# A graph network on one core: ScalarE weights all eight batches of a chunk in 27 alternating tiles

## The chip, the core and the metric

The kernel runs on one core of a Trainium2 chip. The metric is device time in microseconds, from the start to the end of one launch. The core's engines work side by side and meet at semaphores: TensorE (PE in the profile, PEld for its weight loads), VectorE (DVE), ScalarE (ACT), GpSimd (POOL), and SyncE (SP), which here issues most transfers.

## What is computed

Two graph layers over 12500 nodes of 64 features and 400000 edges that are sorted by target. The work around the change belongs to the first one. Each edge gets K = 3 Gaussian weights from its three attributes; the features of its source node are weighted by each, and the 3 x 64 values are summed over the edges of each target node, beside a count of the edges:

```python
gauss = jnp.exp(jnp.sum(-0.5 * diff * diff / (EPS + sigma[None] ** 2), axis=-1))
xj = x[src] @ g
msg = jnp.einsum('eko,ek->eo', xj.reshape(E, K, OUT_DIM), gauss)
summed = jax.ops.segment_sum(msg, dst, num_segments=N_NODES)
```

The kernel sums first and multiplies by `g` afterwards. The second layer averages neighbours twice; the kernel does that with matrices of edge counts, which it makes in the same pass as the first layer's sums.

## The kernel before

**Tiles and chunks.** The edges are cut into 98 tiles of 4096 (32 batches of 128, one batch a column of the 128 partitions). A tile has U = 4 chunks of CB = 8 batches. For each chunk GpSimd gathers the 8 x 128 source rows by indirect transfers into `gath` (line 501), two tiles ahead. Then each batch is multiplied by its three weights into `wgath` (8 x 192 values a partition; two sides, taken in turn by the chunks). TensorE multiplies one-hot matrices of the targets, which VectorE makes (lines 1326 and 1329), with `wgath` and so sums over the edges (line 796, 8 matmuls in float32 that show as 16); where a chunk's targets span two tiles of 128 nodes, it does all this twice ("a chunk of two parts"). VectorE adds the sums to the node's totals (line 1249).

**Who weights.** ScalarE weights the first RB = 4 batches of a chunk, with one activation for each batch and kernel (line 548, 12 instructions of 64 elements); VectorE weights the other four with one multiplication of 4 x 3 x 64 elements (line 1312). TensorE waits for both, by `a_wg` and `a_wgd` (lines 787 and 789); GpSimd waits for both of two tiles before, ahead of the gathers into the same place (lines 496 and 498).

**Counts.** In between, a tile makes its matrix of edge counts in 16 units of two windows: VectorE makes one-hot operands, TensorE multiplies them (`unit`, lines 815 and 821) into one of three PSUM buffers, ScalarE copies the buffer to `stage` (line 587). TensorE's unit n waits for the copy of unit n - 3; the first unit of a tile waits for all copies of the tile before:

```python
            def evacuated(t, n):

                if n == 0:
                    pe.wait_ge(a_evac, t * NU + 2)
                elif n >= 3:
                    pe.wait_ge(a_evac, t * NU + n)
```

VectorE has four slots of operands for the units to come, and its first unit of an even tile waits for nearly all units of the tile before. After a tile's first units VectorE and TensorE also finish the tile before (`listed`: a further multiplication, line 768, an addition into `stage`, line 1460, which waits for that tile's copies, and its bound, line 1425), and SyncE then loads the indices of the tile three on.

**Order.** Every engine runs its own program in order. For a chunk u this is, on TensorE, units 4u and 4u + 1, the chunk u, units 4u + 2 and 4u + 3; on VectorE likewise, with `prepare` (lines 1304 to 1334) after unit 4u + 1. ScalarE's window u (`windows`, line 568) waits for the side of `wgath` and for the landed gather of chunk u + 1, and then has the copies of units 4u to 4u + 3; behind them stand the rows of chunk u + 1, of one, two, one and no batches (`ROWS`), that is 3, 6, 3 and 0 activations. The last window of a tile makes the rows of the next tile's first chunk.

**The alternating tiles.** Places q = 3 to 29 of the order alternate: odd places are merged tiles (`merged_counts`, lines 1380 to 1409), where a window's operand is one pair of comparisons on VectorE (lines 1396 and 1397); even places are tiles with two pairs a window (`tile_counts` with `pairs_w = 2`; `ones_at`, lines 1267 and 1269), where VectorE has about three times as much to do for a unit. In the even tiles ScalarE also makes copies for a later merged tile, in four blocks behind the copies of units 7 to 10 (`copied`, line 564).

Of the kernel before, what the change touches and what calls it, by code (L numbers as in the profile page):

```python
# [9 lines left out]
ALU = mybir.AluOpType  # L10
# [3 lines left out]
P = 128  # L14
D = 64
# [33 lines left out]
ROWS = (1, 2, 1, 0)  # L49
RB = sum(ROWS)  # L50


# [11 lines left out]
def gnn_kernel(nc, x, src, dst, attr, g, mu, sigma, root_w, bias, w_self1, w_neigh1, b1,  # L64
# [18 lines left out]
    with ExitStack() as ctx:  # L83
# [427 lines left out]
        def _(act):  # L511
# [30 lines left out]

            def rows(s, u, v):

                for b in range(sum(ROWS[:v]), sum(ROWS[:v + 1])):
                    bb = u * CB + b
                    for k in range(K):
                        ins = act.activation(wgath[:, u % 2, b, k * D:(k + 1) * D], gath[:, s, bb, :], ACT.Copy,  # L548
                                             scale=cols[:, s, 1 + k, bb:bb + 1])
                    if b == RB - 1:  # L550
                        ins.then_inc(a_wg, 1)
# [15 lines left out]

            def windows(i, s, last=False, merged=None, m=None):
                act.wait_ge(a_st[s], 16 * i + 1)
                act.sem_inc(s_tick[2], 1)  # L570
                for u in range(U):
                    ahead = u < U - 1 or not last
                    s2, u2 = (s, u + 1) if u < U - 1 else (1 - s, 0)
                    i2 = i if (u < U - 1 or s == 0) else i + 1
                    if ahead:

                        act.wait_ge(a_chunk, 2 * U * i + (U * s + u + 2))
                        act.sem_inc(s_tick[2], 1)
                        if u2 == 0:
                            act.wait_ge(a_col, 64 * i2 + (32 * s2 + 33))  # L580
                            act.sem_inc(s_tick[2], 1)
                        act.wait_ge(a_g[s2][u2], 16 * CB * (i2 + 1))
                        act.sem_inc(a_land, 1)
                    for jj in range(4):
                        j = 4 * u + jj
                        act.wait_ge(a_used, 2 * NU * i + (s * NU + j + RU + 1))
                        act.copy(stage[:, s, :, j * 2 * W:(j + 1) * 2 * W].rearrange("p h (w n) -> p w h n", w=2),  # L587
                                 pu[j % 3][:, :, 0:CW].rearrange("p w (h n) -> p w h n", n=W)).then_inc(a_evac, 1)
                        if ahead:
                            rows(s2, u2, jj)  # L590
                        if merged == "run" and j == NU - 4:
                            copied(m, 1 - s)
                        if merged == "parts" and 7 <= j < 11:
                            copied(m, 1 - s, j - 7)
# [8 lines left out]
            windows(0, 1)  # L603
            windows(1, 0, False, "parts", 0)
            with act.Fori(0, NI, 1) as i:
                windows(i + 1, 1)
                windows(i + 2, 0, False, "parts", i + 1)
            windows(QC // 2 - 1, 1)
            with act.Fori(0, (QM - QC) // 2 - 1, 1) as i:
# [388 lines left out]
        def _(dve):  # L998
# [304 lines left out]

            def prepare(t, s, u):

                dve.wait_ge(a_land, U * t + (u + 1))
                dve.sem_inc(s_tick[3], 1)
                dve.wait_ge(a_chunk, U * t + (u + 1))
                dve.sem_inc(s_tick[3], 1)
                n, side = CB - RB, u % 2  # L1310
                here = cols[:, bass.ds(s, 1), :, u * CB:(u + 1) * CB].rearrange("p o f b -> p (o f) b")
                V.tensor_tensor(wgath[:, side, RB:CB, 0:K * D].rearrange("p b (k d) -> p b k d", d=D),  # L1312
                                gath[:, bass.ds(s, 1), u * CB + RB:(u + 1) * CB, :].rearrange("p o b d -> p (o b) d")[:, :, None, :]
                                .broadcast_to([P, n, K, D]),
                                here[:, 1:1 + K, RB:CB].rearrange("p k b -> p b k")[:, :, :, None].broadcast_to([P, n, K, D]),
                                ALU.mult).then_inc(a_wgd, 1)
                first = part_of(words[T_CHUNK + u], 0, P, 0, NT - 1)
# [61 lines left out]

            def merged_counts(q, t, s=None, behind=2, following=None):  # L1380

# [6 lines left out]
                for u in range(U):  # L1388
                    for n in range(u * NU // U, (u + 1) * NU // U):
# [13 lines left out]
                        if n % (NU // U) == 1:  # L1403
                            prepare(q, s, u)
                        if following is not None:
# [58 lines left out]

            def tile_counts(q, t, pairs_w, late=True, s=None, following=None):
                other = slot_of(q + 1) if s is None else 1 - s
# [5 lines left out]
                for u in range(U):  # L1472
                    for n in range(u * NU // U, (u + 1) * NU // U):
# [17 lines left out]
                        if n % (NU // U) == 1:  # L1491
                            prepare(q, s, u)
                        if following is not None:
# [11 lines left out]
            with dve.Fori(0, NI, 1) as i:  # L1505
                merged_counts(i * 2 + (DT + 1), i + TM, s=1)
                tile_counts(i * 2 + (DT + 2), i + (DT + 1), 2, s=0, following=(i + (TM + 1), i + 1))
            merged_counts(QC - 1, TM + NI, s=1)
            with dve.Fori(0, QM - QC, 1) as i:
# [245 lines left out]
```

## Time and profile before

| | |
|---|---|
| median of three runs | 7294.69 us (7290.93 to 7294.84) |
| profiled execution | 7286.43 us, span 7284.6 us |
| VectorE busy | 4358.9 us, 60% |
| ScalarE busy | 2702.6 us, 37% |
| TensorE matmul busy | 4935.3 us, 68% |
| GpSimd busy | 3429.5 us, 47% |
| line 548, ScalarE's rows | 4704 instructions, 1254.8 us |
| line 587, ScalarE's copies | 1568 instructions, 1259.8 us |

All times are in microseconds from the start of the span. Busy time of an engine overlaps with that of others, and neighbouring instructions of one engine overlap a little, so that the distance from one start to the next is shorter than the duration shown. A timeline merges neighbours of one kind (x3, x6). What stands in brackets is the time in which the engine was idle before the instruction, and what it was that let it go on.

### The profile page before, as it was taken

What the parts mean: (1) busy time and instruction counts of PE and PEld (TensorE: products, weight loads), DVE (VectorE), ACT (ScalarE), POOL (GpSimd) and SP (SyncE); (2) the same over time, 40 slices, a digit from 0 to 9 for tenths busy, and PEclk for the clock granted to TensorE, in tenths of its full rate; (3) what the DMA queues carried; (4) which work ended last, traced back from release to release, by engine and by line L of the source; (5) the groups of instructions that cost most, each with busy time, mean ns of one, the idle gap of its engine ahead of it and who ended that gap; (6) DMA issues with size and microseconds to landing.
All of it is one profiled execution on the core that took longest, in us unless ns stands there. A gap on an engine that the chain in (4) does not pass through costs nothing.

```text
span 7284.6 us, 142374 instructions
## 1 busy us (share of the span) xinstructions
PE 4935.3 (68%) x35195; PEld 3953.5 (54%) x35196; DVE 4358.9 (60%) x15089; ACT 2702.6 (37%) x8317; POOL 3429.5 (47%) x3146
## 2 busy tenths in 40 slices
PE   1566565656655666666665555565645999999999
PEld 1223343434433444444444444444435999999999
DVE  5667887788777777777766666666634222222222
ACT  3113554445444455544555555556511000000000
POOL 5013666667666677777777777777700000000000
PEclk5557888888887788888878888888855999999999
DMA  3001222222222232223233333322322999999998
GB/s 75 29 24 49 76 94 93 74 76 94 92 74 73 93 95 93 94 76 94 94 95 95 95 95 95 95 89 88 90 64 85 381 382 381 382 367 386 386 385 341
DMA packets 258223, 1081.28 MB, mean 148 GB/s; under 512 B 140102, under 2 KB 144230, under 8 KB 194406
## 3 DMA queue, kind: packets, MB, share of 16 engines
q1 hardware_dynamic: 142806, 968.66, 34.2%
q0 software_dynamic: 100352, 102.96, 7.8%
q10 hardware_dynamic: 14902, 8.11, 0.5%
q14 instruction: 137, 1.12, 0.0%
q8 instruction: 26, 0.43, 0.0%
HBM read 751.67 MB, written 327.81 MB: 148 GB/s over the span
## 4 chain that ended last, share of the span: by engine, by line
PE 38%; DVE 19%; issue 14%; POOL 12%; DVEq 11%; ACT 3%; DMA 2%; SPq 0%; ACTq 0%; POOLq 0%
PE pw L969 22%; POOL rE L501 12%; PE pw L796 8%; DVE rE L1269 5%; PE pw L821 3%; DVEq L1478 3%; DVEq L1302 2%; DVE rE L1329 2%; DVE rE L1267 2%; PE pw L768 2%; DMA rE<-in_x,idx 1%; DVE rE L1397 1%; PE pw L936 1%; DVEq L1254 1%; ACT rE L548 1%
## 5 line engine op out<-in xcount | busy, mean ns | idle before, releaser
L501 POOL DMA_INDIRECT rE<-in_x,idx x3136 | 3427.3, 1093 | 1851.6 <-issue 1807.7
L796 PE MATMUL pw<-rE 128*128 128x193 f32 x7824 | 1678.6, 375 | 860.9 <-DVE rE L1329 819.7
L587 ACT CAST rB<-pw 128x792 bf16<-128x792 f32 x1568 | 1259.8, 814 | 2531.1 <-PE pw L821 1108.2
L796 PEld LDWEIGHTS pw<-rE 128*128 128x128 f32 x7824 | 1532.0, 221 | 1064.0 <-DVE rE L1329 993.6
L548 ACT ACTIVATE rE<-rE,cols 128x64 f32<-128x64 f32 x4704 | 1254.8, 344 | 9.4 <-DMA tab<-tab_d 9.4
L821 PE MATMUL pw<-rE 128*128 128x396 f16 x3840 | 790.9, 352 | 482.3 <-DVE rE L1269 428.0
L1269 DVE TENSOR_SCALAR rE<-iperm,gr 128x392 f16<-128x392 f16 x3840 | 1054.2, 315 | 0.0
L821 PEld LDWEIGHTS pw<-rE 128*128 128x128 f16 x3840 | 363.6, 102 | 850.6 <-DVE rE L1269 540.2
L969 PE MATMUL pw<-rE,rA 128*128 128x192 bf16 x9604 | 809.8, 246 | 0.1
L969 PE MATMUL pw<-rB,rA 128*128 128x192 bf16 x9604 | 809.7, 246 | 0.1
L969 PEld LDWEIGHTS pw<-rE,rA 128*128 128x128 bf16 x9604 | 789.9, 98 | 1.5
L969 PEld LDWEIGHTS pw<-rB,rA 128*128 128x128 bf16 x9604 | 789.8, 98 | 1.5 <-issue 0.2
L815 PE MATMUL pw<-rE 128*128 128x396 f16 x1600 | 384.0, 359 | 395.8 <-ACT rB L587 253.4
L665 ACT COPY gcol<-pw 128x128 f32<-128x128 f32 x196 | 52.2, 266 | 1491.5 <-PE pw L977 1490.4
L1329 DVE TENSOR_TENSOR rE<-iota,local 128x1024 f32<-128x1024 f32 x489 | 593.2, 1213 | 0.0
L1267 DVE TENSOR_TENSOR rE<-iota,lr 128x256 f16<-128x256 f16 x1920 | 542.7, 283 | 53.6 <-PE pw L815 16.1
L1397 DVE TENSOR_SCALAR rE<-iperm,wf 128x392 f16<-128x392 f16 x1600 | 538.9, 337 | 0.0
L1396 DVE TENSOR_SCALAR rE<-iota_h,wf 128x128 f16<-128x128 f16 x1600 | 401.9, 251 | 202.4 <-issue 177.5
L768 PE MATMUL pw<-rE 128*128 x822 | 310.8, 484 | 217.6 <-DVE rE L1262 125.4
L815 PEld LDWEIGHTS pw<-rE 128*128 128x128 f16 x1600 | 137.3, 100 | 579.3 <-issue 279.8
L1249 DVE TENSOR_TENSOR rA<-pw,rA 128x193 f32 x491 | 173.3, 353 | 400.9 <-PE pw L796 395.9
L1312 DVE TENSOR_TENSOR rE<-rE,cols 128x768 f32 (+1 forms) x392 | 371.9, 949 | 58.0 <-DVE wbase L1420 37.0
(257 smaller groups left out, 2618.8 us busy)
## 6 DMA issues: line engine op xcount, KB each, us to landing
rA<-count SPq DMA_DIRECT2D x392, 1568.0 KB, 8.4
count<-rB SPq DMA_DIRECT2D x98, 3136.0 KB
rE<-in_x,idx POOLq DMA_INDIRECT x3136
cols<-cols_d SPq DMA_DIRECT2D x98, 64.0 KB
cols_d<-rA SPq DMA_DIRECT2D x3, 1568.0 KB, 6.7
rA<-in_edge_attr ACTq DMA_DIRECT2D x1, 4608.0 KB
out<-gcol ACTq DMA_DIRECT2D x97, 32.0 KB, 5.9
count<-rB SPq DMA_DIRECT2D x8, 224.0 KB, 2.0
```

What stands on the lines that cost most here:

```text
L501: pool.indirect_dma_start(out=gath[:, s, u * CB + b, :], out_offset=None, in_=x, in_offset=bass.IndirectOffsetOnAxis(ap=idx[:, s, u * CB + ...
L548: ins = act.activation(wgath[:, u % 2, b, k * D:(k + 1) * D], gath[:, s, bb, :], ACT.Copy, scale=cols[:, s, 1 + k, bb:bb + 1])
L587: act.copy(stage[:, s, :, j * 2 * W:(j + 1) * 2 * W].rearrange("p h (w n) -> p w h n", w=2), pu[j % 3][:, :, 0:CW].rearrange("p w (h n) -> ...
L768: ins = pe.matmul(bank[:, 0:CW], lo1h[:, bass.ds(r, 1), :, b].rearrange("p o c -> p (o c)"), comp[:, bass.ds(r, 1), b, :].rearrange("p o c ...
L796: ins = pe.matmul(sums[side][:, 0:AW], onehot[:, side, bb, :], wgath[:, side, bb, :], start=(bb == 0), stop=(bb == CB - 1))
L815: ins = pe.matmul(pu[n % 3][:, w, 0:CW], lo_flat[:, r, w, :], comp[:, r, w, :], start=True, stop=True)
L821: ins = pe.matmul(pu[n % 3][:, w, 0:CW], lo1h[:, r, :, b], comp[:, r, b, :], start=(p == b == 0), stop=(p == pairs_w - 1 and b == 1))
L969: ins = pe.matmul(pb[s][:, 0:TW], ring[:, s, hi, :], table[:, hi].rearrange("p c d -> p (c d)"), start=False, stop=False, skip_group_check ...
L1267: V.tensor_tensor(lo1h[:, r], iota_2[:], lr[:, None, bass.ds(even, 2)].broadcast_to([P, P, 2]), ALU.is_equal)
L1269: ins = V.tensor_scalar(comp[:, r, h, 0:GW], iperm[:], float(GW * j), gr[:, bass.ds(at + h, 1)], ALU.add, ALU.is_equal)
L1329: V.tensor_tensor(onehot[:, side], iota[:, None, :].broadcast_to([P, CB, P]), local[:, :, None].broadcast_to([P, CB, P]), ALU.is_equal).th ...
L1397: ins = V.tensor_scalar(comp[:, r, w, 0:GW], iperm[:], parts[:, 0, j:j + 1], None, ALU.is_equal)
```

## The change

In the alternating tiles ScalarE weights all eight batches of each chunk: two batches, six activations, behind each of a window's four copies (`ROWS_ALL`). The semaphore `a_wg` is raised after the last of them, thus behind the fourth copy and no longer behind the third. VectorE's multiplication is left out there, with its two waits; VectorE only raises `a_wgd`. The other tiles keep the old split. The window before the stage makes the first chunk of its first tile in the new way, and the last window of the stage makes the next tile's first chunk in the old way.

```diff
@@ -48,6 +48,7 @@
 ROWS = (1, 2, 1, 0)
 RB = sum(ROWS)
+ROWS_ALL = (2, 2, 2, 2)
...
@@ -540,14 +541,14 @@
-            def rows(s, u, v):
+            def rows(s, u, v, split=ROWS):
 
-                for b in range(sum(ROWS[:v]), sum(ROWS[:v + 1])):
+                for b in range(sum(split[:v]), sum(split[:v + 1])):
                     bb = u * CB + b
                     for k in range(K):
                         ins = act.activation(wgath[:, u % 2, b, k * D:(k + 1) * D], gath[:, s, bb, :], ACT.Copy,
                                              scale=cols[:, s, 1 + k, bb:bb + 1])
-                    if b == RB - 1:
+                    if b == sum(split) - 1:
                         ins.then_inc(a_wg, 1)
...
-            def windows(i, s, last=False, merged=None, m=None):
+            def windows(i, s, last=False, merged=None, m=None, here=ROWS, following=ROWS):
...
                         if ahead:
-                            rows(s2, u2, jj)
+                            rows(s2, u2, jj, here if u2 else following)
...
-            windows(1, 0, False, "parts", 0)
+            windows(1, 0, False, "parts", 0, ROWS, ROWS_ALL)
             with act.Fori(0, NI, 1) as i:
-                windows(i + 1, 1)
-                windows(i + 2, 0, False, "parts", i + 1)
-            windows(QC // 2 - 1, 1)
+                windows(i + 1, 1, here=ROWS_ALL, following=ROWS_ALL)
+                windows(i + 2, 0, False, "parts", i + 1, ROWS_ALL, ROWS_ALL)
+            windows(QC // 2 - 1, 1, here=ROWS_ALL)
...
-            def prepare(t, s, u):
-
-                dve.wait_ge(a_land, U * t + (u + 1))
-                dve.sem_inc(s_tick[3], 1)
-                dve.wait_ge(a_chunk, U * t + (u + 1))
-                dve.sem_inc(s_tick[3], 1)
+            def prepare(t, s, u, on_act=False):
+
                 n, side = CB - RB, u % 2
                 here = cols[:, bass.ds(s, 1), :, u * CB:(u + 1) * CB].rearrange("p o f b -> p (o f) b")
-                V.tensor_tensor(wgath[:, side, RB:CB, 0:K * D].rearrange("p b (k d) -> p b k d", d=D),
...
+                if on_act:
+                    dve.sem_inc(a_wgd, 1)
+                else:
+                    dve.wait_ge(a_land, U * t + (u + 1))
+                    dve.sem_inc(s_tick[3], 1)
+                    dve.wait_ge(a_chunk, U * t + (u + 1))
+                    dve.sem_inc(s_tick[3], 1)
+                    V.tensor_tensor(wgath[:, side, RB:CB, 0:K * D].rearrange("p b (k d) -> p b k d", d=D),
...
             with dve.Fori(0, NI, 1) as i:
-                merged_counts(i * 2 + (DT + 1), i + TM, s=1)
-                tile_counts(i * 2 + (DT + 2), i + (DT + 1), 2, s=0, following=(i + (TM + 1), i + 1))
-            merged_counts(QC - 1, TM + NI, s=1)
+                merged_counts(i * 2 + (DT + 1), i + TM, s=1, on_act=True)
+                tile_counts(i * 2 + (DT + 2), i + (DT + 1), 2, s=0, following=(i + (TM + 1), i + 1), on_act=True)
+            merged_counts(QC - 1, TM + NI, s=1, on_act=True)
```

## Rows read from the trace of the kernel before

**Rows 1.** Busy us by stretch: PE, PEld, DVE, ACT, POOL; PEclk, DMA, GB/s.

```profile
680.00:2087.00 1407.00, 853.33 (x4224) 567.23 (x4225) 1130.19 (x4216) 688.97 (x2138) 936.88 (x853) 0.87 0.27 84
```

**Rows 2.** Groups by line, 680 to 2087 us: | busy us, mean ns.

```profile
L1312 DVE TENSOR_TENSOR rE<-rE,cols 128x768 f32<-128x768 f32 x108 | 102.3, 947 | 6.4 <-DVE wbase L1420 6.4
```

**Rows 3.** VectorE's timeline, even tile: start, duration (us), line, [idle before, releaser].

```profile
1406.89 0.55 DVE L1269 TENSOR_SCALAR rE<-iperm,gr 128x392 f16<-128x392 f16 x2
1407.36 0.95 DVE L1312 TENSOR_TENSOR rE<-rE,cols 128x768 f32<-128x768 f32 x1
1408.23 0.22 DVE L1326 TENSOR_SCALAR local<-cols,tile 128x8 f32<-128x8 f32 x1
...
1410.20 0.46 DVE L1326 TENSOR_SCALAR local<-cols,tile 128x8 f32<-128x8 f32 x1 [0.35 <-DVE rE L1329]
```

**Rows 4.** Timelines, even tile: TensorE's chunks 2 and 3, ScalarE's merge copies.

```profile
878.58 2.89 PE L796 MATMUL pw<-rE 128*128 128x193 f32 x16 [0.87 <-DVE rE L1329]
...
891.61 2.89 PE L796 MATMUL pw<-rE 128*128 128x193 f32 x16 [0.87 <-DVE rE L1329]
...
875.14 1.33 ACT L564 COPY sca<-gm 128x2 f32 x8 [1.90 <-issue]
...
878.04 0.83 ACT L564 COPY sca<-gm 128x2 f32 x8
```

**Rows 5.** Timeline of ScalarE, odd tile of 1429 us.

```profile
1441.67 0.82 ACT L587 CAST rB<-pw 128x792 bf16<-128x792 f32 x1 [7.29 <-PE pw L815]
1442.39 0.82 ACT L548 ACTIVATE rE<-rE,cols 128x64 f32<-128x64 f32 x3
1443.12 1.52 ACT L587 CAST rB<-pw 128x792 bf16<-128x792 f32 x2
...
1445.95 1.55 ACT L548 ACTIVATE rE<-rE,cols 128x64 f32<-128x64 f32 x6
1447.40 0.81 ACT L587 CAST rB<-pw 128x792 bf16<-128x792 f32 x1
```

**Rows 6.** Timeline of TensorE, same odd tile: chunks 1 and 2.

```profile
1443.73 2.89 PE L796 MATMUL pw<-rE 128*128 128x193 f32 x16 [0.60 <-ACT rE L548]
...
1449.45 2.89 PE L796 MATMUL pw<-rE 128*128 128x193 f32 x16 [0.61 <-ACT rE L548]
```

**Rows 7.** Timelines, odd tile of 804 us: third, seventh copy; chunk 1; next tile.

```profile
816.55 0.82 ACT L587 CAST rB<-pw 128x792 bf16<-128x792 f32 x1 [7.74 <-PE pw L815]
...
826.47 0.82 ACT L587 CAST rB<-pw 128x792 bf16<-128x792 f32 x1 [4.08 <-PE pw L815]
...
818.61 2.89 PE L796 MATMUL pw<-rE 128*128 128x193 f32 x16 [0.60 <-ACT rE L548]
...
841.40 1.72 PE L821 MATMUL pw<-rE 128*128 128x396 f16 x8 [2.87 <-DVE rE L1269]
```

**Rows 8.** Timelines, two odd tiles: third copy; first unit of the next tile.

```profile
1128.69 0.82 ACT L587 CAST rB<-pw 128x792 bf16<-128x792 f32 x1 [12.01 <-PE pw L815]
...
1148.93 2.04 PE L821 MATMUL pw<-rE 128*128 128x396 f16 x8 [2.97 <-DVE rE L1269]
...
1333.40 0.82 ACT L587 CAST rB<-pw 128x792 bf16<-128x792 f32 x1 [12.11 <-PE pw L815]
...
1358.15 2.82 PE L821 MATMUL pw<-rE 128*128 128x396 f16 x8 [2.87 <-DVE rE L1269]
```

**Rows 9.** Timeline of VectorE, odd tile, chunk 0.

```profile
808.86 0.96 DVE L1312 TENSOR_TENSOR rE<-rE,cols 128x768 f32<-128x768 f32 x1 [0.46 <-DVE wbase L1420]
```

**Rows 10.** TensorE after idle time (timeline); busy us as in rows 1.

```profile
898.78 1.52 PE L821 MATMUL pw<-rE 128*128 128x396 f16 x8 [2.92 <-DVE rE L1269]
...
811.40 4.78 PE L796 MATMUL pw<-rE 128*128 128x193 f32 x16 [4.46 <-DVE rE L1329]
...
811.00:816.00 5.00, 4.59 (x16) 4.55 (x17) 5.00 (x21) 0.00 (x0) 3.09 (x3) 0.57 0.95 401
```

**Rows 11.** Timeline of GpSimd: first gather of a tile.

```profile
914.86 1.20 POOL L501 DMA_INDIRECT rE<-in_x,idx  x1 [10.78 <-issue]
```

More of the change, by code:

```diff
@@ L1302, in words_of @@
                 dve.load(words, tab[0:1, bass.ds(s * TW_, T_X + 2)])
-            def prepare(t, s, u):
-                dve.wait_ge(a_land, U * t + (u + 1))
-                dve.sem_inc(s_tick[3], 1)
-                dve.wait_ge(a_chunk, U * t + (u + 1))
-                dve.sem_inc(s_tick[3], 1)
+            def prepare(t, s, u, on_act=False):
                 n, side = CB - RB, u % 2
                 here = cols[:, bass.ds(s, 1), :, u * CB:(u + 1) * CB].rearrange("p o f b -> p (o f) b")
-                V.tensor_tensor(wgath[:, side, RB:CB, 0:K * D].rearrange("p b (k d) -> p b k d", d=D),
[L1313 to L1316, printed above, removed]
+                if on_act:
[6 more added lines that the diff above has]
+                    V.tensor_tensor(wgath[:, side, RB:CB, 0:K * D].rearrange("p b (k d) -> p b k d", d=D),
+                                    gath[:, bass.ds(s, 1), u * CB + RB:(u + 1) * CB, :].rearrange("p o b d -> p (o b) d")[:, :, None, :]
+                                    .broadcast_to([P, n, K, D]),
+                                    here[:, 1:1 + K, RB:CB].rearrange("p k b -> p b k")[:, :, :, None].broadcast_to([P, n, K, D]),
+                                    ALU.mult).then_inc(a_wgd, 1)
                 first = part_of(words[T_CHUNK + u], 0, P, 0, NT - 1)
@@ L1378, in merge, with merged_counts @@
                 merge_step(m, 8)
-            def merged_counts(q, t, s=None, behind=2, following=None):
+            def merged_counts(q, t, s=None, behind=2, following=None, on_act=False):
                 other = slot_of(q + 1) if s is None else 1 - s
@@ L1403, in merged_counts @@
                         if n % (NU // U) == 1:
-                            prepare(q, s, u)
+                            prepare(q, s, u, on_act)
                         if following is not None:
@@ L1463, in listed, with tile_counts @@
                 bound_of(t, s)
-            def tile_counts(q, t, pairs_w, late=True, s=None, following=None):
+            def tile_counts(q, t, pairs_w, late=True, s=None, following=None, on_act=False):
                 other = slot_of(q + 1) if s is None else 1 - s
@@ L1491, in tile_counts @@
                         if n % (NU // U) == 1:
-                            prepare(q, s, u)
+                            prepare(q, s, u, on_act)
                         if following is not None:
```

## Prediction, made before the changed kernel was run

> **What bounds the kernel now.** The change touches 27 of the 98 tiles, those that run from 680 to 2087 us, so I read that stage and not the whole span. The busy times by stretch come first [rows 1]: in these 1407 us VectorE works 1130 us (80%), ScalarE 689 us (49%). That looks like room on ScalarE, but it is a mean over two kinds of tile that take turns: 14 merged tiles (q = 3, 5, ... 29; "odd" below) and 13 two-pair tiles (q = 4, 6, ... 28; "even"). The groups by line give the count [rows 2]: 108 multiplications of VectorE (4 chunks in each of 27 tiles; 128x768, so four batches by three kernels of 64).
>
> Next the timeline of an even tile on VectorE [rows 3]: instructions follow each other without idle time, and the multiplication holds the engine for 0.87 us from its start to the next one's. TensorE's chunks in that tile kind come 13.0 us apart [rows 4]. VectorE sets the pace here.
>
> Then an odd tile. On ScalarE [rows 5] copies and rows stand back to back: a copy takes 0.72 us from start to start, three rows 0.73, six rows 1.45. On TensorE [rows 6] chunks start 5.72 us apart, and what ends the wait before them is L548, ScalarE's rows. Four copies and twelve rows are 4 x 0.71 + 12 x 0.242 = 5.7 us, the same number: with chunks of one part ScalarE has no idle time between the copy at 1441.67 and the last chunk. So in one tile kind the work is taken off the engine that paces it, and in the other it is put on the engine that paces it.
>
> **The change part by part.** *VectorE's multiplication, even tiles.* Four are taken out of each, 4 x 0.87 = 3.5 us if all is regained. The engine's own register work then lies open; where it does so today, at the second part of a chunk, it costs 0.35 us [rows 3]. So 0.52 to 0.87 us a chunk; I take 0.75, since before the multiplication no idle time shows although two waits and two semaphore steps stood there. 13 x 4 x 0.75 = **-39 us** (-27 to -45). The two waits that go with it (for the gather and for the side of wgath) pass to ScalarE, which has them already ahead of its window's copies.
>
> *Does ScalarE fit into the even tiles?* Its window there becomes 4 copies (2.9 us) and 24 rows (24 x 0.242 = 5.8 us), and in one window three blocks of the merge's copies (0.83 us each), 11.2 us, or 11.9 us in the one that holds the 1.9 us of loading registers and 1.33 us of copies [rows 4], against a chunk distance of 13.0 - 0.8 = 12.2 us. It fits with little over. The last row now comes after the fourth copy instead of the third, and TensorE wants it two units (some 5 of the 13.0 us) after that copy's own unit; copy and rows need 0.7 + 1.45 us. Cost nil; if that cover went (a window over 12.2 us) it would be the difference, under 1 us a chunk.
>
> *Rows on ScalarE, odd tiles.* Now six rows stand behind each copy, so a window is 4 x (0.71 + 1.44) = 8.6 us instead of 5.7. I follow the tile that starts at 804 us [rows 7], whose second chunk has two parts. Its third copy starts at 816.55. The rows for chunk 1 end after copy, rows, copy, rows: 0.71 + 1.44 + 0.71 + 1.55 = 4.41 us later, at 820.96, where now three rows behind that copy do. Chunk 1 starts 0.5 us behind (today 818.61). A chunk of two parts lets the next copy start 7.86 us after the chunk (818.61 to 826.47), so at 829.3; two copies with their rows later, at 833.7, the rows for chunk 2 are done. Chunk 2 has one part and is hidden: its copy could start 0.5 + 2.89 + about 0.4 (the unit ahead of the copy, an estimate) = 3.8 us after the rows, ScalarE gets there after 4.3. The rows for chunk 3 are done 8.6 us on, at 842.35. Three copies with rows and the fourth copy take 3 x 2.15 + 0.82 = 7.3 us: 849.6. The even tile's first unit waits for that last copy (line 804), so it starts at 849.75; today it starts at 841.40. That is 8.35 us. The two ends among the other tiles [rows 8], worked in the same way: two parts in chunk 0 (1128.69 + 4.41 + 8.62 + 8.62 + 7.28 = 1157.6, against 1148.93) 8.8 us; two parts in chunks 0 and 3 (1333.40 + 4.41 + 2 x 8.62 + 8.36 + 2.97 = 1366.4, against 1358.15) 8.35 us. With 8.5 us for 14 tiles **+119 us**. What follows is not cushioned: the even tile's whole chain on VectorE hangs on that first unit and on the late windows behind it.
>
> The Trainium skill says under "Rules for kernel authors" of ScalarE: Activation LUTs that a multiplication belongs on VectorE and not on ScalarE. The trace agrees for this shape: twelve activations of 64 elements (12 x 0.242 = 2.9 us) replace one instruction of 0.87 us.
>
> *VectorE's multiplication, odd tiles.* It only matters for chunk 0, which TensorE awaits from VectorE. There 0.46 us of idle time and 0.87 us of work stand today [rows 9]; some of the idle time stays. -0.5 to -1.3 us, I take -0.8: 14 x 0.8 = **-11 us**. For the later chunks ScalarE comes last, and the gain is nothing.
>
> *TensorE's clock.* In the odd tiles TensorE will stand idle for about 3.4 us before each of chunks 1 to 3 (from the unit that follows the third copy to 0.5 us behind the rows). The rows [rows 10] show full clock after a gap of 2.92 us (eight matmuls in 1.52 us) and half clock after one of 2.87 us in another tile ([rows 8], 2.82 us), and after 4.46 us a chunk of 4.78 us instead of 2.89, at a granted clock of 0.57, which is mostly the lower level, 1.2 GHz. So the new gap stands between. If the clock holds, the cost is nil. If it falls each time, a chunk takes 1.9 us more, of which 0.5 is hidden where it has one part: 2 x 1.4 + 1.9 = 4.7 us a tile. A gap of 3.4 us is nearer to 2.9 us, where both happen, than to 4.5: half, 2.4 us, 14 x 2.4 = **+34 us** (0 to +66).
>
> *Gathers.* GpSimd waits for ScalarE's rows of two tiles before, which now come 3 to 9 us later. It has 10.8 us of idle time in each pair of tiles ahead of the first gather [rows 11], and the pair gets longer, not shorter. Nil; without that cover the same few microseconds a pair. SyncE's queue is moved past nothing: its loads wait for lists and bounds, which move with the tile.
>
> **The sum.** -39 + 119 - 11 + 34 = +103 us. The profiled execution took 7286.43 us (span 7284.6), 8.3 us or 0.11% under the median of 7294.69. On its own time the sum gives 7389 us, on the median 7398 us, which I predict: 1.4% slower. About 0.2% is what a measurement of this kernel can tell from no change.
>
> **The rivals.** *The clock holds.* Speaks for it: gaps of 2.9 us with full clock afterwards in most pairs. The sum without its clock term is +69: 7364 us; with the other terms at their lower ends (-45 + 14 x (8.35 - 1.3)) +53: 7348 us.
>
> *The clock falls before every chunk.* -39 + 119 - 11 + 66 = +135: 7430 us; with -27 instead of -39 and nothing of the 11 but 7, 7446.
>
> *ScalarE has room, and the change gains.* By occupancy VectorE is the engine to relieve, and ScalarE, idle half of the stage, the one to give to. The mechanism would be that ScalarE's further rows in the odd tiles lie in its waits, as those behind the first two copies of a tile do (7.3 us of idle time there [rows 5]); then each odd tile gains its 0.8 and each even one 3.0 to 3.5 us: 7294.7 - 11 - 39 to 45 = 7239 to 7245 us. It decides from the point where four copies and 24 rows take less than 5.7 us, a row thus under (5.7 - 2.9)/24 = 0.12 us. The rows show 0.242. Against it, then, by a factor of two; what is left is that the odd tiles are less bound than the three I worked out. The Trainium skill has this as its advice in Perfetto Trace Analysis, "Optimizing Scalar/DVE Operations": where DVE is saturated, giving some work to Scalar may make sense. The trace bears it out for the even tiles and not for the odd ones.
>
> *The two kinds balance, or the edit does little.* If the rows' lateness were worth only 3 us an odd tile, for instance because the first unit of the even tile were not held by the last copy, 14 x (3 - 0.8) - 39 = -8 us: 7287 us, within 0.2%. Line 804 speaks against it.
>
> **How the numbers follow.** Forecast, the clock falls in part (7370 to 7425): 0.55. Clock holds (7345 to 7370): 0.22. Clock falls always (7425 to 7446): 0.12. Together slower 0.89, with 0.01 for a slower case that I have not seen: 0.90. Balanced: 0.05. ScalarE has room: 0.05. The range of 8 in 10 runs from 7345, the lower end of the second case, to 7435, a little way into the third.
>
> **What would show it.** Right: in odd tiles ScalarE without idle time from the third copy on, chunks 1 to 3 on TensorE 8.6 us or more apart, "ACT L548" or "ACT L587" as what ends its waits, the first unit of the even tile 8 to 13 us later after the tile's start; in even tiles chunks 12.2 to 12.5 us apart and still "DVE L1269". Durations of chunks 1 to 3 (2.9 or 4.3 to 4.8 us) tell the clock's part. Wrong: chunks of odd tiles still under 6 us apart, or even tiles that wait for ScalarE or for a gather.

## The result: 2.7% slower, beyond the range

The changed kernel takes 7491.47 us (median, 7488.24 to 7495.46), the kernel before 7292.56 us beside it: a ratio of 1.0275 [1.0264, 1.0286], about 199 us more. The forecast was 7398 us, 7345 to 7435. Its direction holds, its size does not: half of the loss was not in the sum.

Three stretches share it, in one profiled execution of each kernel. They are cut at VectorE's first copy for a tile: the alternating stage (q = 3 to 29), the one-pair stage (q = 30 to 61, whose code the change does not touch), and the tail (q = 62 to 97, untouched too). First the busy times by stretch of the kernel before (columns as in [rows 1]), in that order:

```profile
679.90:2086.30 1406.40, 852.67 (x4220) 566.60 (x4221) 1129.75 (x4214) 688.27 (x2135) 936.58 (x852) 0.87 0.27 84
2086.30:3639.00 1552.70, 972.10 (x4614) 689.52 (x4612) 1165.96 (x4043) 755.35 (x2085) 1101.23 (x992) 0.82 0.28 89
3639.00:5254.20 1615.20, 959.75 (x4375) 730.15 (x4375) 1043.44 (x3496) 940.95 (x3363) 1177.63 (x1116) 0.82 0.30 94
```

The same stretches of the changed kernel:

```profile
680.10:2251.00 1570.90, 958.61 (x4209) 656.45 (x4209) 1042.60 (x4106) 989.01 (x3416) 904.27 (x859) 0.81 0.24 75
2251.00:3897.70 1646.70, 991.18 (x4623) 702.05 (x4623) 1178.67 (x4043) 758.00 (x2094) 1078.47 (x1023) 0.80 0.27 85
3897.70:5467.00 1569.30, 956.49 (x4375) 725.23 (x4375) 1049.46 (x3496) 938.27 (x3364) 1136.06 (x1090) 0.82 0.31 96
```

So +164.5 us in the stage that was changed, +94 us in a stage that was not, and -46 us in another that was not; together 212.6, and the profiled spans (7284.6 and 7496.5 us) differ by 211.9. In the first stretch VectorE gave up 87 us, ScalarE took on 301, and the granted clock went from 0.87 to 0.81.

What answers to [rows 2]: VectorE's multiplication is gone from the stage, and ScalarE's rows have doubled. Groups by line, 680 to 2251 us, changed kernel (line numbers shift by 1 to 4):

```profile
L549 ACT ACTIVATE rE<-rE,cols 128x64 f32<-128x64 f32 x2571 | 661.8, 342 | 0.0
L797 PE MATMUL pw<-rE 128*128 128x193 f32 x2000 | 479.4, 407 | 233.5 <-ACT rE L549 142.3 <-DVE rE L1333 90.8
```

Of TensorE's chunks the same view before the change (680 to 2087 us):

```profile
L796 PE MATMUL pw<-rE 128*128 128x193 f32 x2015 | 398.5, 354 | 163.0 <-DVE rE L1329 154.2 <-ACT rE L548 8.6
```

They now wait 142.3 us for ScalarE's rows, against 8.6 us before, and a mean matmul of theirs takes 407 ns against 354. Both are to be seen in one odd tile. ScalarE's timeline there, which answers to [rows 5]:

```profile
854.37 0.82 ACT L588 CAST rB<-pw 128x792 bf16<-128x792 f32 x1 [1.16 <-PE pw L816]
855.08 1.54 ACT L549 ACTIVATE rE<-rE,cols 128x64 f32<-128x64 f32 x6
856.52 0.80 ACT L588 CAST rB<-pw 128x792 bf16<-128x792 f32 x1
857.22 1.54 ACT L549 ACTIVATE rE<-rE,cols 128x64 f32<-128x64 f32 x6
858.66 0.80 ACT L588 CAST rB<-pw 128x792 bf16<-128x792 f32 x1
```

From the first of these copies on, copies and rows stand back to back, six rows 1.44 us from start to start, as the prediction had them. TensorE in the same tile, chunks 1 to 3 and the next tile's first unit, which answers to [rows 6] and [rows 7]:

```profile
835.29 4.26 PE L797 MATMUL pw<-rE 128*128 128x193 f32 x16 [3.49 <-ACT rE L549]
...
849.43 4.56 PE L797 MATMUL pw<-rE 128*128 128x193 f32 x16 [3.46 <-ACT rE L549]
...
859.28 4.35 PE L797 MATMUL pw<-rE 128*128 128x193 f32 x16 [3.46 <-ACT rE L549]
...
867.38 2.82 PE L822 MATMUL pw<-rE 128*128 128x396 f16 x8 [2.87 <-DVE rE L1270]
```

The waits of 3.46 us were forecast (3.4). Behind every one of the three the sums take 4.3 to 4.6 us, not 2.89. The tile is no exception: the 14 odd tiles have 42 such waits, of 3.46 to 3.54 us, and behind all 42 the sums take 4.2 to 5.5 us. The granted clock in two of these stretches (columns as in [rows 1]):

```profile
849.50:854.00 4.50, 4.50 (x18) 4.36 (x19) 1.56 (x4) 3.70 (x14) 3.28 (x3) 0.62 0.08 13
859.30:863.60 4.30, 4.30 (x17) 4.10 (x18) 0.00 (x0) 3.75 (x14) 3.08 (x5) 0.64 0.14 23
```

Means of 0.62 and 0.64 are mostly the lower level, 1.2 GHz. The higher one, 2.4 GHz, is still granted when the sums begin, and the clock falls after they have begun. Shorter stretches of the second one:

```profile
859.30:860.50 1.20, 1.20 (x7) 1.20 (x8) 0.00 (x0) 1.20 (x6) 0.90 (x2) 1.00 0.16 27
860.50:861.50 1.00, 1.00 (x6) 1.00 (x5) 0.00 (x0) 1.00 (x3) 0.69 (x2) 0.51 0.09 14
```

The chain of the odd tile, from its first unit at 817.60 to 867.38, is 49.8 us long; before it was 37.15.

### The profile page after: what moved, and what is told of

Read it like the earlier page. It is cut to its first block, busy times and chain, and to the rows that moved or that the text cites. A ratio compares the mean times of both kernels' runs of the same rounds, so it can differ in the third digit from the quotient of the medians.

```text
span 7496.5 us, 143350 instructions
## 1 busy us (share of the span) xinstructions
PE 5059.5 (67%) x35195; PEld 4051.8 (54%) x35196; DVE 4289.3 (57%) x14981; ACT 3004.6 (40%) x9613; POOL 3318.9 (44%) x3146
## 3 DMA queue, kind: packets, MB, share of 16 engines
q14 instruction: 353, 2.89, 0.1%
## 4 chain that ended last, share of the span: by engine, by line
PE 45%; DVE 22%; DVEq 13%; issue 13%; ACT 6%; DMA 1%; ACTq 1%; SPq 0%
PE pw L970 21%; PE pw L797 14%; DVE rE L1270 5%; DVEq L1303 4%; DVE rE L1333 3%; ACT rE L549 3%; DVEq L1482 3%; PE pw L822 3%; DVE rE L1268 2%; PE pw L769 2%; PE pw L816 2%; DVE rE L1401 1%; ACT rB L588 1%; DVE rE L1400 1%; PE pw L937 1%
## 5 line engine op out<-in xcount | busy, mean ns | idle before, releaser
L502 POOL DMA_INDIRECT rE<-in_x,idx x3136 | 3316.7, 1058 | 2157.3 <-issue 1979.9
L797 PE MATMUL pw<-rE 128*128 128x193 f32 x7824 | 1768.8, 390 | 950.8 <-DVE rE L1333 778.3
L797 PEld LDWEIGHTS pw<-rE 128*128 128x128 f32 x7824 | 1617.4, 232 | 1150.3 <-DVE rE L1333 937.6
L549 ACT ACTIVATE rE<-rE,cols 128x64 f32<-128x64 f32 x6000 | 1577.0, 344 | 8.4 <-DMA tab<-tab_d 8.4
L822 PE MATMUL pw<-rE 128*128 128x396 f16 x3840 | 823.5, 364 | 542.6 <-DVE rE L1270 539.5
L816 PE MATMUL pw<-rE 128*128 128x396 f16 x1600 | 382.4, 357 | 332.4 <-DVE rE L1401 235.2
L1695 DVE TENSOR_TENSOR gcol<-pw,bias_t 128x64 f32<-128x64 f32 x98 | 22.0, 225 | 564.2 <-PE pw L983 564.1
```

The source lines that it names most:

```text
L502: pool.indirect_dma_start(out=gath[:, s, u * CB + b, :], out_offset=None, in_=x, in_offset=bass.IndirectOffsetOnAxis(ap=idx[:, s, u * CB + ...
L797: ins = pe.matmul(sums[side][:, 0:AW], onehot[:, side, bb, :], wgath[:, side, bb, :], start=(bb == 0), stop=(bb == CB - 1))
L816: ins = pe.matmul(pu[n % 3][:, w, 0:CW], lo_flat[:, r, w, :], comp[:, r, w, :], start=True, stop=True)
L822: ins = pe.matmul(pu[n % 3][:, w, 0:CW], lo1h[:, r, :, b], comp[:, r, b, :], start=(p == b == 0), stop=(p == pairs_w - 1 and b == 1))
```

## The experiments

### Is the one-pair stage's loss one of place?

The instruction queue carried more in the changed kernel. Its traffic in the one-pair stage (packets, MB, share), of the kernel before:

```profile
q14 instruction: 8, 0.07, 0.0%
```

of the changed kernel:

```profile
q14 instruction: 163, 1.34, 0.3%
```

At the head of each one-pair tile VectorE waits for nothing that the profile shows, and longer than before. VectorE's timeline at such a head, before:

```profile
2752.50 0.32 DVE L1346 COPY lr<-locol 128x40 bf16 x2 [4.99 <-issue]
```

and after the change:

```profile
2967.62 0.32 DVE L1350 COPY lr<-locol 128x40 bf16 x2 [7.38 <-issue]
```

Over the 32 heads of the stage this idle time grew from 107.7 to 186.7 us, 79 of the 94 us. In the stage that was changed the queue's packets rose as well (95 before, 156 after), but VectorE's idle time of this kind did not (105.8 and 102.6 us): more packets alone show no cost.

Theory: the alternating loop lost some of VectorE's instructions, so the next loop, its body unchanged at 346 instructions, starts 32 earlier in VectorE's stream (2579 instead of 2611), and at that place its instructions are loaded anew in every pass. Rival: the stage suffers from a state that the new split leaves behind. Padding tells them apart: in the changed kernel it takes the loop back to its place, in the kernel before it takes it away.

```diff
+            for _ in range(33):                      # 97 in the kernel before
+                dve.sem_inc(s_tick[3], 1)
             with dve.Fori(0, QM - QC, 1) as i:
                 tile_counts(i + QC, i + T4, 1)
```

> The changed kernel with 33 semaphore increments on VectorE ahead of its loop over the one-pair tiles, so that this loop starts at VectorE's instruction 2611, as before the change (2579 after it). Nothing else differs, and the increments take under 3 us once. Theory (the loop's place in the instruction stream decides whether it is loaded anew in every pass): the one-pair stage, 1552.4 us before and 1646.4 after, comes back to about 1552; the instruction queue's packets in it fall from 163 to about 8; the tail, 46 us shorter after, gets its 46 back; the total is 7491 - 94 + 46, about 7443. Rival (the one-pair stage is slow for something that the new split itself leaves behind, such as the state of the gathers or of the clock): the total stays at 7491, within 10 us.

Measured: 7445.7 us, ratio 1.0212 [1.0195, 1.0229]; one-pair stage 1556.1 us, tail 1615.4. The queue in the one-pair stage:

```profile
q14 instruction: 7, 0.06, 0.0%
```

> The kernel before with 97 such increments ahead of VectorE's loop over the one-pair tiles, which then starts at 2707: the place that it has after the change (2579) plus 128 instructions. No row is split anew. Theory of the loop's place, if what counts is the place within a block of 128 instructions: the one-pair stage goes from 1552 to about 1646, with some 160 packets of instructions in it where 8 stood, the tail gives 46 back, total about 7340. Rival (not the place): 7293 within 10 us. A middle value would say that the place counts, but not by blocks of 128.

Measured: 7335.13 us, 1.0067 [1.005, 1.0084]; one-pair stage 1637.7 us, tail 1569.3. The queue:

```profile
q14 instruction: 163, 1.34, 0.3%
```

Both come out as the theory has it, within 5 us of its totals. 46 us of the loss are thus no property of the new split: they go away with a pad that does nothing. Two more places:

> The kernel before with 32 semaphore increments ahead of VectorE's one-pair loop, which then starts at instruction 2642. Theory (the place within 128 instructions decides; slow at 2579 and 2707, fast at 2611): no forecast for this place from the theory alone, one-pair stage either 1552 us with about 8 packets of instructions in it, or about 1640 with about 160; values between would show a loop that is loaded in part. Rival (any other place than 2611 is slow): 1640.

> The kernel before with 64 semaphore increments ahead of VectorE's one-pair loop, which then starts at instruction 2674. As for the start at 2642: one-pair stage either 1552 us with about 8 packets, or about 1640 with about 160, or between. Rival (any other place than 2611 is slow): 1640.

Measured, in a single run each: 7346.2 and 7327.16 us, one-pair stages of 1659.3 and 1640.4 us with 164 and 163 packets. So 2579, 2642, 2674 and 2707 are slow and 2611 is fast. That the fast place is one modulo 128 instructions was not tried (only that the slow place recurs at plus 128); what makes 2611 good stays open.

### Who gives the tail's 46 us back?

The tail is 46 us shorter wherever the one-pair stage is slow. Its own loops stood 32 to 97 instructions away from their old place in those kernels, so place was a rival here too. Theory: GpSimd's gathers pace one-pair stage and tail together, and a slower one-pair stage lets them get ahead. The next kernel slows the one-pair stage and moves the loops behind it by no more than 9 instructions.

```diff
             with dve.Fori(0, QM - QC, 1) as i:
+                with dve.Fori(0, 12, 1):
+                    for _ in range(4):
+                        dve.sem_inc(s_tick[3], 1)
                 tile_counts(i + QC, i + T4, 1)
```

> The kernel before, with 48 semaphore increments on VectorE (a loop of 12 passes of 4) at the head of each one-pair tile: a delay in VectorE's stream without any other work; its loops stay within 9 instructions of their place. Theory (GpSimd's gathers set the time of one-pair stage and tail together: a slower one-pair stage lets them keep their lead, and the tail gives it back): if the delay adds about 3 us to each of 32 tiles, the one-pair stage takes up to 96 us more and the tail 40 to 46 us less, as after the change (1569 where 1615 stood). Rival (the tail was shorter after the change because its own loops stood in another place): the tail stays at 1615.

Measured: 7472.39 us, 1.0255 [1.0239, 1.027]. The delay was larger than meant: the one-pair stage took 1776.1 us, 223 more. The tail took 1568.6, 47 less, with its loops 9 instructions from their place and 7 instruction packets in the one-pair stage. The tail itself has 6 such packets in this kernel, in the one before and in the changed one, so its loops are not loaded anew in any of the three. The gathers by stretch tell why (length, GpSimd busy and count of line 501; clock, transfers). Of the kernel before, one-pair stage and tail:

```profile
2086.30:3639.00 1552.70, 1101.23 (x992) 0.82 0.28 89
3639.00:5254.20 1615.20, 1177.63 (x1116) 0.82 0.30 94
```

of the kernel with the slow head:

```profile
2091.20:3867.30 1776.10, 1114.28 (x1030) 0.78 0.25 78
3867.30:5435.90 1568.60, 1131.68 (x1087) 0.82 0.30 96
```

32 tiles need 32 x 32 = 1024 gathers. In the kernel before GpSimd issued 992 in that time, 32 or one whole tile fewer than were used up, and the tail had 1116 left; with a slow head it kept up (1030), as in the changed kernel (1023 in the one-pair stage and 1090 in the tail, where GpSimd has no other instructions). In the tail of the kernel before the gathers stand back to back (GpSimd's timeline):

```profile
4501.14 0.94 POOL L501 DMA_INDIRECT rE<-in_x,idx  x1 [0.30 <-issue]
4502.39 0.95 POOL L501 DMA_INDIRECT rE<-in_x,idx  x1 [0.30 <-issue]
4503.64 0.94 POOL L501 DMA_INDIRECT rE<-in_x,idx  x1 [0.30 <-issue]
```

At 1.25 us from start to start, the 31 to 38 gathers of lead with which the tail then starts are 39 to 48 us. Counted in the tail itself, 26 to 29 gathers fewer are left; it takes 1.44 to 1.45 us for each of its gathers in all three kernels, so these are 38 to 42 us of the 46 to 47. The tail gives back 46 to 47 us for a one-pair stage that is 94 us longer as for one that is 223 us longer, as a lead would that fills up and cannot grow.

### Why are the sums slow behind each wait?

Theory: the clock. Here TensorE multiplies zeros into unread columns while it waits for ScalarE's rows; the rows come no sooner.

```diff
                 many = part_of(words[u // 2], u % 2, P, NT)
+                if warm and u:      # merged tiles of the alternating stage
+                    pe.wait_ge(a_oh[u % 2], pe.snap(oh[u % 2], min_val=1, max_val=1 << 24) + 1)
+                    pe.matmul(sums[u % 2][:, 256:512], zero[:, 0:P], zero[:, 0:2 * P], start=True, stop=True)
+                    with pe.Fori(0, 5, 1):
+                        for _ in range(4):
+                            pe.matmul(sums[u % 2][:, 256:512], zero[:, 0:P], zero[:, 0:2 * P], start=True, stop=True)
                 pe.wait_ge(a_wg, U * t + (2 * U + u + 1))
```

> As e1_after_moved_loop, and TensorE multiplies zeros by zeros (21 matmuls of 256 columns, into a part of the sums' bank that nothing reads) while it waits for ScalarE's rows ahead of chunks 1 to 3 of the merged tiles; the output is the same. The waits themselves (3.46 us each) stay. Theory (the sums behind each wait are slow because the clock fell in it): chunks 1 to 3 go from 3.9 to 4.6 us to about 2.9, the following even tile's first unit from 2.82 to 1.72, so an odd tile and its successor take some 4 to 5 us less; 14 times that is 56 to 70 us below e1_after_moved_loop, about 7380 where that gives 7443. Rival (the sums are slow for another reason, such as ScalarE's and TensorE's use of the same memory): no difference to e1_after_moved_loop within 10 us, or slower where the zeros end later than the rows.

Measured: 7374.81 us, 1.0118 [1.0101, 1.0135], 70.9 us under the kernel with the loop in place alone. TensorE in an odd tile:

```profile
838.49 0.28 PE L790 MATMUL pw<-zero 128*128 128x256 bf16 x1 [0.28 <-DVE rE L1339]
838.60 2.35 PE L793 MATMUL pw<-zero 128*128 128x256 bf16 x20
841.71 2.89 PE L803 MATMUL pw<-rE 128*128 128x193 f32 x16 [0.76 <-ACT rE L549]
...
857.00 2.82 PE L828 MATMUL pw<-rE 128*128 128x396 f16 x8 [3.19 <-ACT rB L588]
```

Its granted clock in those sums:

```profile
841.80:844.50 2.70, 2.70 (x17) 2.63 (x18) 1.70 (x4) 2.70 (x11) 2.08 (x2) 1.00 0.07 12
```

The wait still ends with ScalarE's row, but the sums take 2.89 us at full clock. So idling cost the clock, and by the totals the clock cost 70.9 / 14 = 5.1 us an odd tile. The two traces put less of it there: an odd tile took 51.8 us, with the zeros 47.3 (means of 14, from its first unit on TensorE to the next tile's), so 4.5 us each or 63 us. The later stages, which the zeros do not touch, were 10 us shorter in that execution; among the kernels whose one-pair loop starts at 2611 that stage differs by up to 9 us and the tail by up to 7. The next tile's first unit stayed at 2.82 us, against what I expected: it has a gap of its own.

### The two halves of the change

> The new split in the two-pair (even) tiles alone; the merged (odd) tiles keep the old one; VectorE's one-pair loop starts at 2611 as before the change. Theory (VectorE sets the time of the even tiles, and each multiplication left out on the way to a chunk gives up to 0.87 us): with the clock undisturbed at the tile's start, two gains that were seen after the change and perhaps the two others: 13 x 1.74 to 13 x 3.0 us, 23 to 39 us below the kernel before, 7254 to 7270. Rival (what VectorE leaves out comes back as a wait for ScalarE, whose rows for an even tile's chunk 0 are made in the merged tile's last four units, 12 rows more there): 7293 or slower, up to 13 x 2.9 us = 38 us.

```diff
-            windows(1, 0, False, "parts", 0, ROWS, ROWS_ALL)
+            windows(1, 0, False, "parts", 0, ROWS, ROWS)
             with act.Fori(0, NI, 1) as i:
-                windows(i + 1, 1, here=ROWS_ALL, following=ROWS_ALL)
-                windows(i + 2, 0, False, "parts", i + 1, ROWS_ALL, ROWS_ALL)
-            windows(QC // 2 - 1, 1, here=ROWS_ALL)
+                windows(i + 1, 1, here=ROWS, following=ROWS_ALL)
+                windows(i + 2, 0, False, "parts", i + 1, ROWS_ALL, ROWS)
+            windows(QC // 2 - 1, 1, here=ROWS)
...
-                merged_counts(i * 2 + (DT + 1), i + TM, s=1, on_act=True)
+                merged_counts(i * 2 + (DT + 1), i + TM, s=1)
```

(13 increments keep the one-pair loop at 2611.) Measured: 7267.6 us, 0.9969 [0.9958, 0.9981]: faster than before, by 22 us. The gain that the theory saw is there, a little under its 23 us, and so is the rival's wait. TensorE's chunks 0 to 3 of one even tile, before:

```profile
1056.62 3.29 PE L796 MATMUL pw<-rE 128*128 128x193 f32 x16
1069.63 2.89 PE L796 MATMUL pw<-rE 128*128 128x193 f32 x16 [0.88 <-DVE rE L1329]
...
1083.60 2.89 PE L796 MATMUL pw<-rE 128*128 128x193 f32 x16 [0.87 <-DVE rE L1329]
1096.66 2.89 PE L796 MATMUL pw<-rE 128*128 128x193 f32 x16 [0.88 <-DVE rE L1329]
```

and with the new split in even tiles alone:

```profile
1053.96 2.83 PE L797 MATMUL pw<-rE 128*128 128x193 f32 x16
1065.70 2.89 PE L797 MATMUL pw<-rE 128*128 128x193 f32 x16
...
1078.81 2.89 PE L797 MATMUL pw<-rE 128*128 128x193 f32 x16
1091.05 2.90 PE L797 MATMUL pw<-rE 128*128 128x193 f32 x16
```

Three distances between chunks shrink, from 13.01, 13.97 and 13.06 to 11.74, 13.11 and 12.24 us: 2.95 us in this tile. The head gives 0.9 us back, where VectorE adds the counts of the tile before. The same addition, before:

```profile
1049.48 0.57 DVE L1460 TENSOR_TENSOR rB<-pw,rB 128x396 f32 x1 [1.59 <-ACT rB L587]
```

and in this kernel:

```profile
1046.82 0.57 DVE L1464 TENSOR_TENSOR rB<-pw,rB 128x396 f32 x1 [2.51 <-ACT rB L588]
```

It waits for ScalarE's copies, and among these the rows of the even tile's chunk 0 now stand, six behind each copy in the last window of the odd tile.

> The new split in the merged (odd) tiles alone; even tiles keep the old one; VectorE's one-pair loop starts at 2611 as before the change. Theory (the merged tiles carry the whole loss: six more rows of ScalarE behind each chunk, and behind each wait a slow clock): in the alternating stage the merged tiles take 9 to 12 us more each, 49 to 50 us by the heads of VectorE where 40.2 stood, and hand a slower start to the even tiles: 14 x 12.6 = 176 us above the kernel before, 7290 + 176, 7455 to 7475. Rival (the two halves of the change hinder each other, as the rows of an even tile's chunk 0 are made in the merged tile): then the loss of this one and the gain of the even tiles alone (-22 us) do not add up to the whole change's +156 without the loop's place, and this one comes out under 7430.

The same edit the other way round (21 increments): 7472.33 us, 1.0254 [1.0238, 1.0269], 185 us slower. The alternating stage took 1591.0 us. The odd tiles carry the whole loss; 185 - 22 = 163 stands near the 156 us of both halves with the loop in place.

### Can more be had?

> As e4_even_tiles_only, and in the merged tiles the split goes the other way: ScalarE makes three batches' rows for a chunk (one behind each of the first three copies) and VectorE multiplies five in place of four. Theory (ScalarE's rows set the pace of the merged tiles): 3 rows of 0.24 us = 0.72 us less ahead of each of chunks 1 to 3, of which at most the 0.60 us that TensorE idles for rows ahead of a chunk can be gained, and 0.24 us more of VectorE ahead of chunk 0: 14 x (0.6 x 3 - 0.24) = 22 us at most below e4_even_tiles_only, 7245 to 7262. Rival (the copies or VectorE's one-hot rows end just as late): 7268, or up to 10 us above.

```diff
+ROWS_ODD = (1, 1, 1, 0)
...
-                n, side = CB - RB, u % 2
+                n, side = CB - rb, u % 2      # rb = 3 in the merged tiles of the stage
```

Measured: 7286.02 us, 0.9996 [0.9987, 1.0005]: worse than the even tiles alone, and by more than the rival's 10 us. VectorE's multiplication of five batches takes 1146 ns instead of 950, and one-hot rows that end a chunk's wait come later by as much. TensorE's chunks 2 and 3 of one odd tile:

```profile
1033.02 2.89 PE L798 MATMUL pw<-rE 128*128 128x193 f32 x16 [1.35 <-DVE rE L1334]
1039.09 2.89 PE L798 MATMUL pw<-rE 128*128 128x193 f32 x16 [1.35 <-DVE rE L1334]
```

With four batches each, VectorE's wait ahead of the same two chunks was 1.14 and 1.15 us; the 0.2 us more are those of the longer multiplication. ScalarE paces the odd tile of [rows 6], VectorE most of the chunks of this one. That is how odd tiles near balance at four and four would look; no split between four and eight was run.

> As e4_even_tiles_only, and TensorE multiplies zeros by zeros (20 matmuls of 256 columns into a bank that the next unit overwrites) ahead of chunk 0 of each merged tile, where it waits 4.5 us for VectorE's one-hot rows and then takes 4.3 to 4.8 us for sums that take 2.89 elsewhere. The output is the same. Theory (chunk 0 is slow because the clock fell in the wait, and ScalarE's first copy of the tile waits for it): 14 x 1.4 to 14 x 1.9 = 20 to 27 us below e4_even_tiles_only, about 7245. Rival (another engine is as late there, or the zeros themselves run past the one-hot rows): 7268 or above.

```diff
                 many = part_of(words[u // 2], u % 2, P, NT)
+                if warm and u == 0:
+                    with pe.Fori(0, 5, 1):      # 2 in the next kernel
+                        for _ in range(4):
+                            pe.matmul(pu[2][:, 1, 0:2 * P], zero[:, 0:P], zero[:, 0:2 * P], start=True, stop=True)
                 pe.wait_ge(a_wg, U * t + (2 * U + u + 1))
```

Measured: 7267.57 us, 0.9971 [0.996, 0.9982], nothing gained. TensorE at chunk 0:

```profile
1011.67 4.42 PE L791 MATMUL pw<-zero 128*128 128x256 bf16 x20 [2.00 <-issue]
1015.89 3.35 PE L801 MATMUL pw<-rE 128*128 128x193 f32 x16
```

The sums are faster (3.35 us for 4.48 with the even tiles alone) but start behind the zeros, which themselves ran slowly.

> As e7_even_8_busy_chunk0 with 8 zero matmuls in place of 20 ahead of chunk 0 of each merged tile. There the 20 began 2.0 us into the wait and took 4.42 us at half clock, so they ended 2.7 us after the time at which the sums began without them; the sums then took 3.35 us where 4.48 stood. Theory (it was the zeros' length that ate the gain): 8 zeros take 1.8 us and end within the wait; the sums take 3.4 to 4.4 us, a gain of 0.1 to 1.1 us in 14 tiles, 1 to 15 us below e4_even_tiles_only, 7252 to 7267. Rival (chunk 0's time is hidden or the few zeros leave the clock down): 7268 within 6 us, sums at 4.4 us or more.

Measured: 7259.49 us, 0.9963 [0.9949, 0.9977]. The time lies where the theory put it and outside the rival's 6 us, but the sums speak for the rival: behind eight zeros they took 4.70 us in the same tile. The interval overlaps that of the even tiles alone, so a gain by the few zeros is not shown. Of the versions that beat both kernels, the even tiles alone is the plainest.

## Why the prediction was wrong

**What the change does to the rest of the kernel was never asked.** The largest miss is a term that is not in the sum. The step that failed is "I read that stage and not the whole span": the prediction said nil for the gathers and looked only inside the 27 tiles. The code that the change shortens shifts a later loop: +94 us there, -46 in the tail, net 46 (7491.5 to 7445.7).

The terms inside the stage are to be read from the traces. From a tile's first unit on TensorE to the next tile's, in us (means of 14 odd and 13 even tiles):

| | odd | even |
|---|---|---|
| kernel before | 38.7 | 66.3 |
| changed kernel, loop in its place | 51.8 | 64.6 |
| the same with zeros in the waits | 47.3 | 64.7 |
| even tiles alone | 39.6 | 64.0 |
| odd tiles alone | 51.4 | 67.0 |

**TensorE's clock, +34 (0 to +66).** The mechanism was named, the size was wrong: 63 us by the tiles (14 x 4.5), 70.9 by the totals, about the upper end. The step that failed is "nearer to 2.9 us, where both happen, than to 4.5: half": behind all 42 waits of some 3.5 us the sums were slow (4.2 to 5.5 us). The case that it always falls, 4.7 us a tile, stands beside 4.5 to 5.1 measured. Without the moved loop the time is 7446 us, the far end of the rival "The clock falls before every chunk".

**Even tiles, -39 (-27 to -45).** Measured -22 by themselves, short of the range. The step that failed is "It fits with little over ... Cost nil". It held inside the even tiles, which gave 13 x 2.3 = 30 us back. But the rows of their chunk 0 are made in the odd tile's last window: the odd tiles became 0.9 us longer, 12 us in all (18 us net by the tiles, 22 by the totals), and in the tile shown the copies made VectorE wait 0.9 us more at the head. In the changed kernel some even tiles gain nothing: the one shown takes 65.6 us from its first unit at 867.38 to the next tile's at 932.96, against 65.4 before (841.40 to 906.83), and its first unit takes 2.82 us where 1.72 stood [rows 7]. All 13 together gained 17 us there, and 23 with the loop in its place.

**Rows in odd tiles, +119, and chunk 0, -11.** Together +108. With the clock held for chunks 1 to 3 an odd tile takes 47.3 us instead of 38.7: 14 x 8.6 = 120 us, chunk 0 included. The step by which ScalarE's copies and rows were followed through the window was right in size. Chunk 0 was not. VectorE's idle time ahead of its next step grew from 0.46 [rows 9] to 0.89 us, which ate half of the 0.87:

```profile
822.64 0.23 DVE L1330 TENSOR_SCALAR local<-cols,tile 128x8 f32<-128x8 f32 x1 [0.89 <-DVE wbase L1424]
```

Chunk 0 starts 6.9 us behind the tile's first unit, 0.27 us sooner than before, but its sums take 6.9 us, both parts of two counted, where 6.4 stood (means of 13 tiles, changed kernel and kernel before). The 11 us did not come; why these sums are slower was not tried.

**The sum** by the tiles is 120 + 63 - 23 = 160 us for the stage with the loop in its place, against 156 by the totals; the moved loop adds 46, together 206 against 199 measured. The odd and the even tiles alone, each run by itself, give 185 - 22 = 163.

The rule of the Trainium skill in "Rules for kernel authors" of ScalarE: Activation LUTs, that a multiplication belongs on VectorE, agrees with the odd tiles (185 us slower by themselves), and its advice in Perfetto Trace Analysis, "Optimizing Scalar/DVE Operations", to relieve a saturated VectorE, with the even tiles (22 us faster).

## What to carry to other kernels

Give an engine work only in the stage where the other one sets the pace: here the same edit gained 22 us in one tile kind and lost 185 in the other, and the mean busy share over both (49% and 80%) showed neither. Price a new wait of TensorE like the 3.5 us of these with the sums behind it at half clock. When code is added to or taken from an engine's stream, compare the instruction queue's packets and the idle time at the loop's head in the later loops before you look for any other reason; a pad of a few increments tells.

## What was not expected of the hardware

A loop of 346 VectorE instructions took 48.5 us a pass at one place in the stream and 51.2 to 51.9 at four others, with about 5 instruction packets of 8 KB a pass (163 in 32 passes) where there were 8 in all. Part of this hides: the longer one-pair stage keeps the gathers ahead, and the tail returns 46 us.

Zeros that shall keep TensorE's clock up come too late once it is down. Ahead of chunk 0 it was down already before the tile's first unit, which stands behind 6.16 us of idle time, and 20 zeros that began 2.0 us behind the unit's work took 4.42 us, at a granted clock of 0.50 throughout. TensorE's timeline at that unit:

```profile
1006.98 1.63 PE L820 MATMUL pw<-rE 128*128 128x396 f16 x4 [6.16 <-DVE rE L1405]
```

The clock ahead of it and during the zeros (columns as in [rows 1]):

```profile
1004.00:1007.00 3.00, 0.02 (x1) 0.02 (x2) 0.96 (x6) 0.00 (x0) 0.22 (x1) 0.50 0.07 11
1011.70:1016.00 4.30, 4.30 (x21) 3.04 (x22) 4.30 (x15) 0.00 (x0) 0.94 (x1) 0.50 0.78 299
```

Ahead of chunks 1 to 3, where the zeros began 0.28 us behind other work, 20 took 2.35 us.
